# Second attention: each pair's second probability copy on DVE, with new engine orders and banks

## What was changed

In the second attention (`x`) the first bank of a pair's transposed probabilities is still copied by ACT; the second is copied by a new `p` stage on DVE. The four texts are new from end to end (the same stages, but in a new order and with other banks), in the other parts of the kernel too. Below stand the new code and, of the texts, the lines from the middle of the second attention to the linear attention.

```diff
 PE_ORDER
-p.x0@20 s.x2@41 s.x7@30 o.x1@2 o.x0@7 qx.10@5 p.x3@20 p.x2@43 s.x5@56 s.x4@02 s.x6@17 o.x3@4 o.x2@3 p.x7@64 outx.0@1 p.x5@52 o.x7@1 o.x5@0 tq.0@6
-p.x6@47 quant.0@0 p.x4@42 o.x6@7 o.x4@1 tf.0@0 ffn.0@7 outx.1@6 t1.0@0 qkv1.0@4 tq.1@3 quant.1@1 v1.0@7 tlq.0@4 tf.1@0 tlk.0@1 ffn.1@6 lin.0@0714
-linkv.all@3 t1.1@2 qkv1.1@7 lout.0@6 to.0@5 v1.1@2 tp.0@4 tlq.1@7 out1.0@1 tlk.1@2 vy.all@6 lin.1@7135 ty.0@4 qy.0@4 f.y2@0376 lout.1@4 f.y0@6512
+p.x0@75 s.x2@06 o.x1@3 s.x7@71 o.x0@0 p.x3@35 qx.10@2 p.x2@17 s.x6@64 s.x5@51 s.x4@23 o.x3@7 o.x2@0 p.x7@46 outx.0@2 p.x6@30 o.x7@1 tq.0@4 p.x4@72
+quant.0@4 o.x6@5 p.x5@03 o.x4@4 tf.0@1 o.x5@3 ffn.0@5 outx.1@1 t1.0@3 qkv1.0@0 tq.1@5 quant.1@6 v1.0@0 tf.1@5 tlq.0@1 tlk.0@0 ffn.1@2 linkv.all@0
+lin.0@3541 t1.1@6 qkv1.1@3 lout.0@5 to.0@3 v1.1@2 tp.0@5 tlk.1@3 tlq.1@1 out1.0@4 vy.all@7 lin.1@2054 ty.0@6 qy.0@2 f.y2@1530 lout.1@6 f.y0@2037
 DVE_ORDER
-o.a1 out0.0 nx.0 out0.1 vx.3 nx.1 qx.01 s.x1 s.x0 n.x1 s.x3 m.x1 n.x0 m.x0 qx.11 vx.1 n.x3 m.x3 s.x2 s.x7 n.x2 o.x1 m.x2 n.x7 m.x7 o.x0 s.x5 s.x6 o.x3
-o.x2 n.x5 m.x5 s.x4 n.x6 m.x6 n.x4 outx.0 nq.0 o.x7 o.x5 m.x4 quant.0 o.x6 o.x4 ffn.0 n1.0 outx.1 nq.1 qkv1.0 quant.1 f1.0 tlq.0 ffn.1 n1.1 lin.0
-linkv.all qkv1.1 to.0 f1.1 tlq.1 out1.0 ny.0 lin.1 s.y5 s.y4 s.y0 to.1 s.y1 o.y5 out1.1 o.y4 ny.1 o.y0 o.y1 outy.0 s.y3 nz.0 s.y6 s.y7 mg.0.0 o.y3
+out0.0 nx.0 out0.1 nx.1 qx.01 s.x1 s.x0 s.x3 n.x1 qx.11 vx.3 n.x0 m.x1 m.x0 n.x3 m.x3 vx.1 p.x1 p.x0 s.x2 o.x1 n.x2 s.x7 m.x2 n.x7 p.x3 p.x2 m.x7 s.x6
+o.x0 s.x4 o.x3 o.x2 s.x5 n.x6 m.x6 n.x4 p.x7 n.x5 outx.0 nq.0 m.x4 p.x6 m.x5 p.x4 o.x7 quant.0 p.x5 o.x6 o.x4 o.x5 ffn.0 n1.0 outx.1 nq.1 qkv1.0
+quant.1 f1.0 tlq.0 ffn.1 n1.1 lin.0 qkv1.1 to.0 f1.1 linkv.all tlq.1 out1.0 ny.0 lin.1 s.y5 s.y4 s.y0 to.1 s.y1 out1.1 ny.1 o.y5 o.y4 o.y0 o.y1 outy.0
...
@@ scalar engine, stage "p"
                         for i, u in enumerate(heads(pair)):
+                            if i and ("p", pair) in POSITION["dve"]:
+                                continue
                             b, done = filled(act, att, ("PT", u))
                             nc.scalar.activation(pt[:, slot, i, 0:cols], b[:, 0:cols], ACT.Copy).then_inc(done, 1)
@@ vector engine
+                    if stage == "p":
+                        att, k = pair
+                        b, done = filled(dve, att, ("PT", 2 * k + 1))
+                        cols = 3 * P if att == "att0" else 4 * P
+                        nc.vector.tensor_copy(pt[:, slots(pair)[1], 1, 0:cols], b[:, 0:cols]).then_inc(done, 1)
```

More of the change, by code:

```diff
@@ L48 @@
 PE_ORDER = """
-qkv0.r0@7 qkv0.r1@5 qkv0.r2@2 qkv0.r3@6 f.a1@4053 qkv0.r4@2 qkv0.r5@4 f.a2@2071 qkv0.r6@6 qkv0.v1@4 p.a2@52 qkv0.v0@3 p.a3@75 qkv0.v3@6 qkv0.r7@5
-qkv0.v2@4 f.a3@0237 o.a2@1 o.a3@0 p.a4@64 tern@51 ky.all@2 p.a5@40 o.a4@7 p.a6@05 kx.2@6 o.a5@1 o.a6@4 f.a0@2035 kx.3@7 p.a7@20 kx.1@6 kx.0@5 p.a0@13
-o.a7@0 p.a1@47 o.a0@0 o.a1@6 vx.2@7 out0.0@2 out0.1@1 tx.0@6 vx.3@0 qx.00@5 tx.1@2 qx.01@3 s.x1@50 s.x0@14 s.x3@36 qx.11@2 vx.0@5 p.x1@07 vx.1@3
-p.x0@20 s.x2@41 s.x7@30 o.x1@2 o.x0@7 qx.10@5 p.x3@20 p.x2@43 s.x5@56 s.x4@02 s.x6@17 o.x3@4 o.x2@3 p.x7@64 outx.0@1 p.x5@52 o.x7@1 o.x5@0 tq.0@6
@@ L53 @@
-p.x6@47 quant.0@0 p.x4@42 o.x6@7 o.x4@1 tf.0@0 ffn.0@7 outx.1@6 t1.0@0 qkv1.0@4 tq.1@3 quant.1@1 v1.0@7 tlq.0@4 tf.1@0 tlk.0@1 ffn.1@6 lin.0@0714
-linkv.all@3 t1.1@2 qkv1.1@7 lout.0@6 to.0@5 v1.1@2 tp.0@4 tlq.1@7 out1.0@1 tlk.1@2 vy.all@6 lin.1@7135 ty.0@4 qy.0@4 f.y2@0376 lout.1@4 f.y0@6512
-p.y5@73 to.1@6 o.y5@0 tp.1@3 p.y4@74 out1.1@1 o.y4@0 p.y0@32 p.y1@61 o.y0@5 ty.1@4 o.y1@0 qy.1@1 outy.0@7 f.y1@7215 f.y3@6403 mx.0@1 p.y3@51 mg.0.0@46
-o.y3@5 p.y6@34 p.y7@07 o.y6@4 mg.0.1@35 p.y2@62 mt.0.0@0 o.y7@3 o.y2@4 mt.0.1@71 outy.1@3 mda.0@1 md.0 mx.1@5 mg.1.0@50 mg.1.1@43 mt.1.0@0 mt.1.1@62
+qkv0.r0@3 qkv0.r1@2 qkv0.r2@3 qkv0.r3@6 f.a1@2407 qkv0.r4@5 qkv0.r5@4 f.a2@0671 qkv0.r6@5 qkv0.v3@6 qkv0.v1@4 p.a2@03 qkv0.r7@5 p.a3@26 qkv0.v0@4
@@ new lines @@
+qkv0.v2@3 f.a3@1674 o.a2@3 o.a3@5 p.a4@20 kx.2@6 tern@21 ky.all@0 p.a5@52 o.a4@3 p.a6@14 o.a5@2 o.a6@6 f.a0@3417 p.a7@05 kx.0@2 kx.3@3 kx.1@4 p.a0@26
+o.a7@1 p.a1@75 o.a0@1 o.a1@2 vx.2@0 out0.0@4 out0.1@5 tx.0@3 vx.3@6 qx.00@4 qx.01@3 tx.1@5 s.x1@41 s.x0@05 s.x3@37 qx.11@2 vx.1@1 vx.0@4 p.x1@63
+p.x0@75 s.x2@06 o.x1@3 s.x7@71 o.x0@0 p.x3@35 qx.10@2 p.x2@17 s.x6@64 s.x5@51 s.x4@23 o.x3@7 o.x2@0 p.x7@46 outx.0@2 p.x6@30 o.x7@1 tq.0@4 p.x4@72
+quant.0@4 o.x6@5 p.x5@03 o.x4@4 tf.0@1 o.x5@3 ffn.0@5 outx.1@1 t1.0@3 qkv1.0@0 tq.1@5 quant.1@6 v1.0@0 tf.1@5 tlq.0@1 tlk.0@0 ffn.1@2 linkv.all@0
@@ L57 @@
+lin.0@3541 t1.1@6 qkv1.1@3 lout.0@5 to.0@3 v1.1@2 tp.0@5 tlk.1@3 tlq.1@1 out1.0@4 vy.all@7 lin.1@2054 ty.0@6 qy.0@2 f.y2@1530 lout.1@6 f.y0@2037
+to.1@6 p.y5@42 p.y4@54 tp.1@0 o.y5@6 out1.1@5 o.y4@2 p.y0@71 p.y1@53 ty.1@6 o.y0@1 o.y1@5 qy.1@0 outy.0@1 f.y1@7251 f.y3@4630 mx.0@1 p.y3@51 mg.0.0@46
+o.y3@3 p.y6@50 p.y7@71 o.y6@0 mg.0.1@64 p.y2@52 mt.0.0@0 o.y7@4 o.y2@6 mt.0.1@51 outy.1@7 mda.0@2 md.0 mx.1@1 mg.1.0@20 mg.1.1@67 mt.1.0@3 mt.1.1@67
 mda.1@0 md.1
@@ L59 @@
 ACT_ORDER = """
-sines qkv0.r0 qkv0.r1 qkv0.r2 qkv0.r3 qkv0.r4 s.a2 qkv0.r5 s.a3 s.a4 qkv0.r6 p.a2 qkv0.v0 p.a3 s.a5 qkv0.v1 qkv0.r7 qkv0.v3 qkv0.v2 s.a6 p.a4 s.a7
-p.a5 p.a6 kx.2 tern s.a0 p.a7 s.a1 kx.0 p.a0 p.a1 tx.0 tx.1 qx.00 vx.2 s.x1 s.x0 s.x3 p.x1 p.x0 vx.0 s.x2 s.x7 qx.10 p.x3 p.x2 s.x5 s.x6 s.x4 p.x7
-p.x5 tq.0 p.x6 p.x4 tf.0 t1.0 tq.1 elu.0 v1.0 tf.1 tlk.0 t1.1 lout.0 elu.1 v1.1 tp.0 tlk.1 ty.0 vy.all qy.0 s.y5 s.y4 lout.1 p.y5 s.y0 tp.1 p.y4 s.y1
+sines qkv0.r0 qkv0.r1 qkv0.r2 qkv0.r3 qkv0.r4 s.a2 qkv0.r5 s.a3 qkv0.v3 qkv0.r6 qkv0.v1 s.a4 tern p.a2 s.a5 p.a3 qkv0.v0 qkv0.r7 qkv0.v2 s.a6 p.a4
+kx.2 s.a7 p.a5 p.a6 s.a0 p.a7 kx.0 s.a1 p.a0 p.a1 tx.0 vx.2 qx.00 tx.1 s.x1 s.x0 s.x3 vx.0 p.x1 p.x0 s.x2 s.x7 p.x3 qx.10 p.x2 s.x6 s.x4 s.x5 p.x7
+p.x6 tq.0 p.x4 p.x5 tf.0 t1.0 tq.1 elu.0 v1.0 tf.1 tlk.0 t1.1 lout.0 elu.1 tp.0 v1.1 tlk.1 ty.0 qy.0 vy.all s.y5 lout.1 s.y4 p.y5 p.y4 tp.1 s.y0 s.y1
 p.y0 p.y1 ty.1 qy.1 s.y3 mx.0 s.y6 p.y3 mg.0.0 s.y7 p.y6 s.y2 p.y7 mg.0.1 p.y2 mt.0.0 mt.0.1 mx.1 mg.1.0 mg.1.1 mt.1.0 mt.1.1
@@ L65 @@
 DVE_ORDER = """
-qkv0.r0 qkv0.r1 rot.0 rot.1 qkv0.r2 qkv0.r3 s.a2 rot.2 rot.3 qkv0.r4 s.a3 rot.4 n.a2 qkv0.r5 n.a3 s.a4 m.a2 s.a5 n.a4 m.a3 qkv0.r6 tern m.a4 rot.5
-qkv0.r7 s.a6 o.a2 s.a7 n.a5 m.a5 n.a6 m.a6 o.a3 ternc rot.6 n.a7 ky.all m.a7 o.a4 rot.7 o.a5 s.a0 s.a1 o.a6 n.a0 m.a0 n.a1 kx.1 kx.3 m.a1 o.a7 o.a0
-o.a1 out0.0 nx.0 out0.1 vx.3 nx.1 qx.01 s.x1 s.x0 n.x1 s.x3 m.x1 n.x0 m.x0 qx.11 vx.1 n.x3 m.x3 s.x2 s.x7 n.x2 o.x1 m.x2 n.x7 m.x7 o.x0 s.x5 s.x6 o.x3
-o.x2 n.x5 m.x5 s.x4 n.x6 m.x6 n.x4 outx.0 nq.0 o.x7 o.x5 m.x4 quant.0 o.x6 o.x4 ffn.0 n1.0 outx.1 nq.1 qkv1.0 quant.1 f1.0 tlq.0 ffn.1 n1.1 lin.0
-linkv.all qkv1.1 to.0 f1.1 tlq.1 out1.0 ny.0 lin.1 s.y5 s.y4 s.y0 to.1 s.y1 o.y5 out1.1 o.y4 ny.1 o.y0 o.y1 outy.0 s.y3 nz.0 s.y6 s.y7 mg.0.0 o.y3
-s.y2 o.y6 mg.0.1 o.y7 o.y2 mt.0.1 outy.1 nz.1 mg.1.0 mg.1.1 mt.1.1 md.0 mz.0 md.1 mz.1
+qkv0.r0 qkv0.r1 rot.0 rot.1 qkv0.r2 rot.2 qkv0.r3 s.a2 rot.3 s.a3 qkv0.r4 n.a2 m.a2 s.a4 qkv0.r5 s.a5 rot.4 n.a3 m.a3 qkv0.r6 tern rot.5 n.a4 qkv0.r7
+m.a4 s.a6 n.a5 rot.6 s.a7 o.a2 n.a6 o.a3 rot.7 ternc m.a5 m.a6 ky.all n.a7 m.a7 o.a4 o.a5 s.a0 s.a1 n.a0 m.a0 o.a6 n.a1 m.a1 o.a7 o.a0 kx.3 o.a1 kx.1
+out0.0 nx.0 out0.1 nx.1 qx.01 s.x1 s.x0 s.x3 n.x1 qx.11 vx.3 n.x0 m.x1 m.x0 n.x3 m.x3 vx.1 p.x1 p.x0 s.x2 o.x1 n.x2 s.x7 m.x2 n.x7 p.x3 p.x2 m.x7 s.x6
+o.x0 s.x4 o.x3 o.x2 s.x5 n.x6 m.x6 n.x4 p.x7 n.x5 outx.0 nq.0 m.x4 p.x6 m.x5 p.x4 o.x7 quant.0 p.x5 o.x6 o.x4 o.x5 ffn.0 n1.0 outx.1 nq.1 qkv1.0
+quant.1 f1.0 tlq.0 ffn.1 n1.1 lin.0 qkv1.1 to.0 f1.1 linkv.all tlq.1 out1.0 ny.0 lin.1 s.y5 s.y4 s.y0 to.1 s.y1 out1.1 ny.1 o.y5 o.y4 o.y0 o.y1 outy.0
+s.y3 nz.0 s.y6 s.y7 s.y2 o.y3 mg.0.0 o.y6 mg.0.1 o.y7 o.y2 mt.0.1 outy.1 nz.1 md.0 mg.1.0 mz.0 mg.1.1 mt.1.1 md.1 mz.1
 """
 POOL_ORDER = """
-qkv0.r0 qkv0.r1 qkv0.r2 qkv0.r3 qkv0.r4 qkv0.r5 n.a2 n.a3 qkv0.r6 n.a4 qkv0.r7 n.a5 n.a6 n.a7 n.a0 n.a1 out0.0 tern out0.1 mask1 n.x1 n.x0 n.x3 n.x2
-n.x7 xb.0 n.x5 n.x6 outx.0 n.x4 xb.1 ffn.0 outx.1 ffn.1 out1.0 xby.0 out1.1 xby.1 outy.0 outy.1 md.0 md.1
+qkv0.r0 qkv0.r1 qkv0.r2 qkv0.r3 n.a2 qkv0.r4 n.a3 qkv0.r5 qkv0.r6 n.a4 qkv0.r7 n.a5 n.a6 tern n.a7 n.a0 n.a1 out0.0 out0.1 n.x1 n.x0 n.x3 xb.0 mask1
+n.x2 n.x7 n.x6 n.x4 outx.0 n.x5 ffn.0 xb.1 outx.1 ffn.1 out1.0 xby.0 out1.1 xby.1 outy.0 outy.1 md.0 md.1
 """
```

## The program it belongs to

```python
x = layernorm(x + local_attention(x, L0_W_qkv, L0_W_out))          # 16 heads of 64, window 128      ("a")
x = layernorm(x + cross_attention(x, ctx, Wq, Wk, Wv, Wo, biases)) # 16 heads of 64, 256 keys        ("x")
x = layernorm(x + quantized_ffn(x, weight))                        # Hadamard, 4 bit, ternary weight
x = layernorm(x + linear_attention(x, w_qkv, w_out))               # elu+1 features, causal scan
x = layernorm(x + cross_attention_masked(x, ctx, Wq, Wk, Wv))      # 16 heads of 16                  ("y")
x = layernorm(x + expert_ffn(x, w1, w3, w2))                       # 8 experts of 704, silu gate

def cross_attention(xq, c):                # the part whose copies move
    q, k, v = xq @ Wq + bq, c @ Wk + bk, c @ Wv + bv
    p = softmax(q @ k.T / 8, axis=-1)      # per head
    return concat_heads(p @ v) @ Wo + bo
```

## Where the time went without the edit

| | before |
|---|---|
| median of 3 runs | 195.45 us (193.81 to 195.74) |
| profiled execution, own time | 194.06 us |
| its span, slowest core / all cores | 192.3 us / 190.2 to 192.3 us |
| granted TensorE clock, by core | 0.984 to 0.996 |
| PE busy, share of the span | 170.1 us, 88% |
| DVE | 117.4 us, 61% |
| ACT | 93.1 us, 48% |
| POOL | 54.6 us, 28% |
| chain that ended last, by engine | PE 64%, DVE 14%, ACT 8%, issue 4%, DMA 4%, POOL 3% |

### Its profile

The page is one execution under the profiler, slowest core; times in us unless marked ns, Lnnn a source line. Parts: engine busy times, 40 slices in busy tenths (PEclk is TensorE's granted clock), DMA queues, the critical chain, the costliest instruction groups (busy, mean ns, idle before and its releaser), DMA issues.

```text
span 192.3 us, 4187 instructions; the slowest of 8 cores (190.2 to 192.3 us)
## 1 busy us (share of the span) xinstructions
PE 170.1 (88%) x1508; PEld 125.2 (65%) x1508; DVE 117.4 (61%) x370; ACT 93.1 (48%) x274; POOL 54.6 (28%) x83
## 2 busy tenths in 40 slices
PE   7989999999999999999999875598886977997980
PEld 7768778787867798689888733336555743763440
DVE  0078898795650539785857468757577458634252
ACT  2043886672850037788775014005249919960210
POOL 5056860270220672557364110100200200001011
PEclk9999999999999999999999999969999999999997
DMA  4999999999400077001940039913201997009401
GB/s 137 230 322 359 272 359 324 311 341 314 164 0 0 0 212 252 6 3 30 258 180 0 0 107 279 331 50 86 83 0 22 307 272 319 3 5 311 169 0 55
DMA packets 8612, 31.12 MB, mean 162 GB/s; under 512 B 912, under 2 KB 2320, under 8 KB 7952
## 3 DMA queue, kind: packets, MB, share of 16 engines
q1 hardware_dynamic: 8592, 30.85, 50.3%
HBM read 30.59 MB, written 0.26 MB: 160 GB/s over the span
## 4 chain that ended last, share of the span: by engine, by line
PE 64%; DVE 14%; ACT 8%; issue 4%; DMA 4%; POOL 3%; SPq 1%; POOLq 0%; DVEq 0%; ACTq 0%
PE bank L1080 29%; PE bank L1211 10%; PE bank L1355 5%; PE bank L1169 4%; DMA lin_area<-in_rope_mask 4%; PE bank L1234 3%; PE bank L1240 3%; PE bank L1087 3%; ACT p_area L733 3%; PE bank L1226 2%; POOL t_area L616 2%; DVE p_area L921 2%; ACT p_area L729 2%; PE bank L1189 2%; PE bank L1388 2%
## 5 line engine op out<-in xcount | busy, mean ns | idle before, releaser
L624 POOL TENSOR_SCALAR p_area<-p_area,rowinv 128x128 f32<-128x128 f32 (+1 forms) x32 | 25.1, 798 | 26.2 <-DVE rowinv L933 26.2
L653 POOL TENSOR_SCALAR var_e<-mv 128x1 f32<-128x1 f32 x12 | 2.6, 221 | 87.0 <-DVE mv L843 87.0
L744 ACT ACTIVATE pt_area<-bank 128x512 f32<-128x512 f32 (+1 forms) x48 | 24.0, 563 | 4.0 <-PE bank L1211 3.8
L1080 PE MATMUL bank<-xT,w_area 128*128 128x256 f32 (+1 forms) x128 | 23.2, 332 | 0.9 <-DMA w_area<-in_wqkv 0.9
L1211 PE MATMUL bank<-ident_s,p_area 128*128 128x128 f32 x176 | 23.3, 276 | 0.4 <-ACT p_area L733 0.3
L1211 PEld LDWEIGHTS bank<-ident_s,p_area 128*128 128x128 f32 x176 | 19.5, 141 | 5.3 <-issue 2.1
L1080 PEld LDWEIGHTS bank<-xT,w_area 128*128 128x128 f32 x128 | 19.4, 191 | 4.7 <-DMA w_area<-in_wqkv 1.7
L669 ACT ACTIVATE xT<-bank 128x256 f32<-128x256 f32 x10 | 3.8, 382 | 34.2 <-PE bank L1087 34.2
L729 ACT ACTIVATE p_area<-p_area,negmax 128x128 f32<-128x128 f32 (+1 forms) x32 | 14.1, 445 | 5.4 <-DVE negmax L921 5.4
L731 ACT ACTIVATE p_area<-bank,negmax 128x256 f32<-128x256 f32 x32 | 14.7, 488 | 3.9 <-DVE negmax L906 3.9
L733 ACT ACTIVATE p_area<-p_area,negmax 128x256 f32<-128x256 f32 x32 | 13.5, 500 | 5.5 <-DVE negmax L921 5.5
(11 more groups left out here) (157 smaller groups left out, 333.0 us busy)
## 6 DMA issues: line engine op xcount, KB each, us to landing
w_area<-in_w SPq DMA_DIRECT2D x9, 704.0 KB, 8.4
w_area<-in_w SPq DMA_DIRECT2D x6, 768.0 KB, 10.1
lin_area<-in_w SPq DMA_DIRECT2D x5, 704.0 KB, 11.1
w_area<-in_wqkv SPq DMA_DIRECT2D x8, 256.0 KB, 7.9
qk_area<-in_w SPq DMA_DIRECT2D x2, 704.0 KB, 12.0
w_area<-in_wqkv SPq DMA_DIRECT2D x2, 512.0 KB, 9.5
w_area<-in_wk SPq DMA_DIRECT2D x1, 1024.0 KB, 13.0
w_area<-in_wv SPq DMA_DIRECT2D x1, 1024.0 KB, 16.0
```

What stands on the lines that cost most here:

```text
L624: last = nc.gpsimd.tensor_scalar(p_ring[:, p, i, 0, 0:keys], p_ring[:, p, i, 0, 0:keys], rowinv[:, c, i, 0:1], None, ALU.mult)
L744: nc.scalar.activation(pt[:, slot, i, 0:cols], b[:, 0:cols], ACT.Copy).then_inc(done, 1)
L1080: last = mm(out, lhsT, rhs, start=(i == 0), stop=(i == len(pairs) - 1))
```

## On the chip

The kernel now needs 0.7% more time.

| | before | after |
|---|---|---|
| median (7 runs each) | 194.86 us (193.81 to 195.74) | 196.70 us (195.94 to 196.91) |
| ratio after / before, 95% interval | | 1.007 [1.0038, 1.0102] |
| profiled execution, own time | 194.06 us | 196.91 us |
| its spans, all cores | 190.2 to 192.3 us | 192.5 to 195.1 us |
| DVE / ACT busy | 117.4 / 93.1 us | 122.7 / 89.3 us |

The account below looks back on a forecast made before the run. It took TensorE to bound the kernel where the copies move. Gains of 0.52 + 0.2 + 0.6 = 1.3 us at most, 1.1 counted, with zero for the move, gave 194.3 us, 8 in 10 between 192.4 and 196.1.

Parts of the forecast that it names:

- The failed step: Second attention, PE between tf.0 and ffn.0: o.x5 placed there fills the wait for the quantized tile's copy, 0.52 us.
- moving the copies is worth nothing by itself: Second attention: eight copies from ACT to DVE add 5.5 us to DVE, which has room; the move alone counts zero.
- the bank of the first masking: Linear attention: qkv1.1 takes this bank, no longer waits for both maskings (1.21 us), and can start 0.6 us sooner.
- an earlier transposition tf.1: PE before ffn.1: tf.1 ahead of the transposes of q and k may remove the 0.30 us wait; 0.2 us summed.
- the third attention and the experts: Later stages: chains of exponentials and products keep their length in another order, so nothing is counted.
- qkv1.1 stays slow: Linear attention, second tile's projection: its four matmuls were expected to keep taking 3.61 us.
- The slow side: Near 98 to 106 us, three DVE copies each delay PE 0.69 us: 2 us lost, half the gains gone, 196.9 us.

## Looking back

### Why the prediction was wrong

The forecast was 194.3 us, a gain; the change cost 0.7% (ratio 1.007 [1.0038, 1.0102], 196.7 us). The main cause is the new order between the first and second output projections of the second attention (one for each token tile; "the stretch" below): on every core that stretch of PE grew from 12.65 to at least 14.54 us. With the old order of this stretch put back into the new texts it took 12.62 us; with the new texts kept and all copies back on ACT it still took 14.54 us; and with only the products with V shifted one place in the kernel before it took 13.88 us. The whole kernel's time shows this less sharply: with the old order of the stretch put back and the copies left on DVE the ratio was 1.0036 [1.0018, 1.0055], on another chip; that is half of the cost, and the two intervals overlap.

- **The failed step: o.x5, now the last product with V, put between the transposition of the quantized tile (tf.0) and its product with the weight (ffn.0), takes PE's wait of 0.52 us off the path.** The idle 0.52 us before ffn.0 did go. But a product that fills one gap is missing from another, and I priced only the gap it goes to. All products but the first came one place later, so that one and not two stood behind the first output projection while DVE and POOL made the layer norm: PE's wait there grew from 0.29 to 1.18 us. DVE's normalisation of the next pair stood behind the layer norm and cost 0.51 us more, and the last product's copy 0.29 us. Waits rose by 1.17 us net in place of falling by 0.52, and the same matmuls, more broken up, took 0.73 us more.
- **That moving the copies is worth nothing by itself, since PE is busy throughout.** Wrong too: PE was full because each copy came in time, and what the move costs depends on the order. With the copies put into DVE's old list and nothing else moved, PE stood idle 1.04 us for a bank that DVE emptied late, and 0.32 and 0.87 us for copied probabilities; the stretch grew by 1.31 us to 13.96 us and the time ahead of it by another 1.31 us. With the old order of the stretch in the new texts, copies on DVE took 13.27 us there and on ACT 12.62 us, but ahead of it 36.28 us against 36.67: 0.26 us lost together. In the new order the copies on DVE cost nothing in the stretch and gained the same 0.39 us ahead of it, where with ACT alone PE waits 0.24 us for a bank that ACT empties late. So, up to the second output projection, the move alone cost 2.6 us in one order, 0.3 us in the next, and gained 0.4 us in the last.
- **That qkv1.1, the second tile's projection in the linear attention, starts 0.6 us sooner with the bank of the first masking, and 0.2 us more comes from an earlier transposition tf.1.** The right direction, too large. From the second output projection to qkv1.1 the time fell from 17.54 us to 17.08 at best, 0.46 us for both. qkv1.1 used to start 1.30 us after its layer norm's x was done (123.49 to 124.79 us); now the transposition and copy of x end last, and it starts 1.05 us after (126.56 to 127.61 us). The next wait stood close behind the one that was removed. It was the same with tf.1: PE's 0.30 us ahead of ffn.1 went, and 0.31 us for DVE came ahead of the transposes of q and k.
- **That the third attention and the experts count nothing.** Right to 0.13 us in each of two stretches.
- **That qkv1.1 stays slow, 3.61 us for its four matmuls.** It did not: before, two cores had half the clock there (3.6 us for 1.96), the profiled slowest one among them; after, none had.
- **The slow side: copies delay PE, 196.9 us.** The number came out close to 196.7 us by luck, by another mechanism: without any copy on DVE the stretch was as long.

What was not in the sum at all: ahead of the first output projection of the second attention the new texts take 36.28 us for 35.86, although PE waits for nothing there. They alternate scores and products (8, 16, 8 and 16 matmuls, 82.39 to 86.57 us) where before 16 and 32 ran (81.43 to 85.25 us): 4.18 us for 3.82, 0.36 of the 0.42 us. This is read from the timelines; no run changed it alone. Without the open stretch that follows, the change adds 0.42 and 1.90 us, and gains 0.16 to 0.46 us ahead of qkv1.1 and 0.24 us behind it: 1.6 to 1.9 us, against 1.4 us (0.7 to 2.0) by the ratio.

Open: the 0.61 us ahead of out0.0, the first attention's output projection. On one chip two kernels with the new text there came to it at 58.45 and 58.94 us (medians of the cores), two with the old text at 58.47 and 58.50 us, so the first attention's new order is not shown to cost anything. The two kernels with the old order of the stretch stayed above the kernel before, and about as far as the other stretches say; both ran on a second chip. With copies on DVE, 0.42 us ahead of the stretch and 0.62 us in it, less 0.24 us behind qkv1.1 and 0.16 to 0.46 us ahead of it, leave 0.3 to 0.6 us; measured were 0.36%, 0.7 us (0.35 to 1.08). With copies on ACT, 0.82 us ahead of the stretch, less 0.03 us in it and 0.13 us at the end, and -0.2 to +0.1 us ahead of qkv1.1, leave 0.5 to 0.8 us; measured were 0.5%, 1.0 us (0.61 to 1.36). The clock's falls, which differ from execution to execution, come on top.

### What to carry to other kernels

When an engine that is full gets a new order, count for each wait on another engine's chain what work stands ahead of it, before and after: work that fills one gap leaves another. A full engine in the profile does not mean that its feeders have slack; to see what a later hand-over costs, follow each copy to the product and to the next fill of its bank, in the order that will be run: the same eight copies cost 2.6 us in one order and gained 0.4 us in another. And when a wait is removed, look at what ends second: here it ended only 0.25 us earlier.

### What the runs showed of the hardware

- **The granted clock fell inside the longer stretch on some cores.** After, on cores 0, 4 and 7, it was 1.62 us longer still: 16.17 us. Two stretches of the changed kernel, of core 0 and then of core 5 (its length, then busy us and instructions of PE, PEld, DVE, ACT and POOL, the granted clock, DMA share and GB/s):

```profile
102.80:107.30 4.50, 4.50 (x28) 3.50 (x28) 3.10 (x9) 0.60 (x1) 0.22 (x1) 0.62 0.00 0
```

```profile
102.50:107.00 4.50, 4.50 (x48) 3.78 (x50) 4.26 (x12) 1.19 (x2) 0.19 (x1) 1.00 0.00 0
```

  In the same time core 0 did 28 matmuls at a mean granted clock of 0.62 (part of it at 1.2 in place of 2.4 GHz), core 5 did 48 at 1.00. Just before, PE had stood idle 1.2 us and, after one transposition, 0.5 us, on core 5 as on core 0. In the two kernels with both of these waits (the changed one, and the same with all copies back on ACT) the clock fell in the stretch on 7 of 16 core records, in the six other kernels on none of 48, though one of those, with only the products shifted, had the wait of 1.18 us alone. Why it falls on some cores and not on others was not tried.
- **Where the clock falls decides what it costs.** qkv1.1 took 3.6 us for 1.96 on two cores before (in the other profiled kernels on none to six of eight); the experts' first products (mg.1.0 and mg.1.1) took 6.56 us for 4.87 on one core after; where other engines ended last, as between the second attention's last output projection and qkv1.1, it cost 0.3 us or nothing.
- **Each change of a matmul's array tile costs PE time without a wait.** From the start of a group to the next, 16 products with V took 1.02 us alone and 32 together 1.90 us, not 2.04; 8 scores took 1.06 us and 24 took 2.79 to 2.90, not 3.18. That is 0.14 to 0.19 us for each further group; the records show other array tiles on either side (128*128, 64*128, 128*64). Eight transpositions of probabilities (128*128) took 0.87 us ahead of a group of the same tile (101.58 to 102.45 us before) and 0.97 us ahead of one at 128*64 (103.31 to 104.28 us). The Trainium skill's page "TensorEngine Tiling (Array Packing)", section "Key Properties", says that changing the tiling mode drains TensorE; these rows agree with it.
- A copy of 128x512 float32 from PSUM took 0.68 us on DVE and 0.60 us on ACT: the move made each copy a little longer, too.
